# A three-part transformer head on eight cores: the first bias band loaded and cast later, relative embeddings in one load and one store, value bias added one split later

## The chip, the cores and the metric

The kernel runs on the 8 cores of one Trainium2 chip. Each core has a TensorE for matmuls (PE), a VectorE (DVE), a ScalarE (ACT), a GpSimd (POOL) and a SyncE (SP), which in this kernel issues every DMA. The metric is the time on the device of the slowest core, in microseconds (us). There is no exchange between cores: each computes its share of the output rows from inputs that all get.

## The reference

x is (2, 1024, 128). The layer runs attention A with a relative position bias, a routed block, attention B with a causal mask, and the routed block again. With two rows on its first axis and 16 experts the routed block has a capacity of 2 // 16 = 0 tokens, so all that is left of it is a layer norm with gain and shift. What is computed here, cut to what the change touches:

```python
scores = jnp.einsum('bhid,bhjd->bhij', q, k) / jnp.sqrt(jnp.float32(dk))
pos = jnp.arange(L)
rel_idx = pos[:, None] - pos[None, :] + (L - 1)
bias = rel_emb[:, rel_idx]
attn = jax.nn.softmax(scores + bias[None], axis=-1)
out = jnp.einsum('bhij,bhjd->bhid', attn, v)
return out.transpose(0, 2, 1, 3).reshape(B, L, D)
```

`q`, `k` and `v` are projections of a layer norm of x with biases bq, bk and bv; there are 16 heads of 8 columns. `rel_emb` has 511 columns per head while L is 1024, so an index beyond its end takes its last column: the bias is constant for all pairs of positions outside a corner of 511 diagonals. The result is added to x.

## The kernel before

A core takes one batch (cores 0 to 3 the first, 4 to 7 the second). All of attention A is computed for 1024 tokens, in 16 groups of work: 4 groups of 4 heads, times 4 chunks of 256 queries. `place_of(n)` gives chunk and head group of the n-th. A group is 16 steps (8 blocks of 128 keys, two heads r of a pair at a time); a step is two matmuls of `k2` by `q2` into one of three ring banks (L733), an exponential on ACT (L1022), and later the matmul of the probabilities with the values (L776). Each query row's maximum must be known before: scores are computed once more the other way round (L696) and reduced on DVE (L1214, L1221), `combine` gathers the maxima, POOL splits them into three bf16 parts (`split_maxima`), PE turns them (`maxima`, L709), and ACT writes them into the leading rows of `q2`, where the step's matmul subtracts them.

Float32 accuracy comes from bf16 parts: q and k are cut into three ("cast" on ACT, "remain" on DVE or POOL). For head group 0, PE places the parts into `k2` and `q2` (`akrows`, `aqrows`; ACT copies them out, L1009 and L1014). For the others SP stores the parts to DRAM (`store_rows`, L475) and loads them back in the layout of the heads (`load_k`, `load_q`).

The relative bias, less its saturated value, comes in two forms. `hankel` is a float32 table that DVE adds while it takes maxima (L1221); `load_bias` (L498) reads it from `rel_f_rows` with one shifted row per partition. `band_p` holds three bf16 parts of the same values, which PE adds to the ring banks by a matmul with the identity (`add_far_bias`, L757). For head group 0 `band` is loaded from `rel_f_rows` in float32 (`load_band`, L505) and cut on the core: cast on ACT, subtraction on POOL, cast, subtraction (`tcast`, `tremain`; L981, L1439). For the others POOL cuts `rel_d` (`split_relative`), SP stores the parts to `rel_p_rows` (L572) and `load_band_parts` (L515) loads the shifted rows.

The order on each engine is written out by hand. `program()` makes one list of items; every engine walks through it and does its part of each item, in that order, waiting on semaphores. Items that need a bank take the next of four banks (`work`) in turn, and PE waits until the holder before has been copied or used. SP has its own list: inputs, the pads and `rel_d`, `hankel`, `band`, the rows of group 1, then the rest, and later things as it walks through the program. A `warm` item is a run of matmuls whose results nobody reads.

The first step of the attention stage is the first L733 on PE. What stands ahead of it is called the head here: layer norm, the projections, the cuts, the 16 scores of the first group (`first` in `program()`), three scores of the second (`ahead`), `combine` and `maxima` of group 0.

## Time and profile before

| | |
|---|---|
| median of 3 runs | 335.29 us (334.06 to 339.69) |
| profiled execution | 335.79 us |
| its span, slowest core (3) | 334.0 us |
| spans of the eight cores | 325.5 to 334.0 us |
| PE busy | 291.3 us, 87% |
| DVE busy | 241.4 us, 72% |
| ACT busy | 219.3 us, 66% |
| POOL busy | 77.8 us, 23% |

The span runs from the first to the last instruction of the slowest core; the execution's time is 1.8 us more. Busy shares are means over the whole span, and the head is only its first eighth, so the change has to be read in the timelines of that part. A timeline row gives start, duration, line, operation, output and input; "[5.61 <-DMA ...]" says how long the engine had been idle and what ended it. A row of SP's queue shows when a transfer was issued and how long the issue took, not when it landed.

### The profile page before, as it was taken

How to read it: one execution, taken by the hardware profiler on the slowest of the kernel's cores; microseconds unless marked ns; L12 is line 12 of the kernel's file. 1: busy time of each engine (PE TensorE's matmuls, PEld its weight loads, DVE VectorE, ACT ScalarE, POOL GpSimd, SP SyncE). 2: the span in 40 equal slices, each digit the busy share in tenths (PEclk: the TensorE clock that was granted, in tenths of full speed). 3: DMA queues.
4: the chain of work that ended last, by engine and by line, in shares of the span. 5: the costliest groups of instructions: out<-in, count | busy, mean ns of one | idle time of the engine just before them, and what ended most of it. 6: DMA issues, size and time to landing. Idle time of an engine off the chain costs nothing.

```text
span 334.0 us, 8666 instructions; the slowest of 8 cores (325.5 to 334.0 us)
## 1 busy us (share of the span) xinstructions
PE 291.3 (87%) x3374; PEld 128.2 (38%) x3374; DVE 241.4 (72%) x599; ACT 219.3 (66%) x436; POOL 77.8 (23%) x172
## 2 busy tenths in 40 slices
PE   6866999989899989989889987988997799798982
PEld 2513233323233333324344342443542445255661
DVE  6562786988798799798888879889589231346772
ACT  4644265866777677676778967877777889503860
POOL 7212622094166011030604011113041000020000
PEclk9995599999999999998999999999999999999997
DMA  3292566678504000000121200000012000000000
GB/s 90 46 188 74 117 193 164 174 191 183 124 12 106 29 4 27 27 3 2 50 48 48 53 4 4 4 2 2 2 50 53 3 4 0 6 0 2 2 2 6
DMA packets 18782, 17.55 MB, mean 53 GB/s; under 512 B 2890, under 2 KB 15154, under 8 KB 18742
## 3 DMA queue, kind: packets, MB, share of 16 engines
q1 hardware_dynamic: 18742, 17.00, 21.2%
q8 instruction: 27, 0.44, 0.5%
q14 instruction: 13, 0.11, 0.1%
HBM read 12.76 MB, written 4.23 MB: 51 GB/s over the span
## 4 chain that ended last, share of the span: by engine, by line
PE 39%; DVE 23%; issue 16%; ACT 9%; POOL 6%; DMA 5%; SPq 0%; POOLq 0%; ACTq 0%; DVEq 0%
DVE row_max L1214 13%; PE work L776 10%; PE work L733 6%; PE work L696 6%; PE work L757 5%; ACT probs L1022 4%; DMA band<-rel_f_rows 3%; DVE minus_bmax L1324 2%; DVE work L1221 2%; PE work L861 2%; PE work L873 1%; POOL rstd L1418 1%; PE work L898 1%; DVE stats L1141 1%; DMA rel_f_rows<-rel_d 1%
## 5 line engine op out<-in xcount | busy, mean ns | idle before, releaser
L1022 ACT ACTIVATE probs<-work 128x512 f32<-128x512 f32 x256 | 140.6, 603 | 43.6 <-PE work L757 24.3
L1214 DVE TENSOR_REDUCE row_max<-work 128x1 f32<-128x512 f32 (+1 forms) x240 | 143.0, 631 | 31.9 <-PE work L696 31.4
L696 PE MATMUL work<-k,q 51*128 51x512 bf16 x256 | 83.1, 395 | 9.8 <-ACT k L1009 4.7
L733 PE MATMUL work<-q,k 51*128 51x256 bf16 x512 | 84.9, 274 | 1.5 <-ACT q L996 1.2
L776 PE MATMUL work<-probs,v_aug 128*9 128x256 f32 x1024 | 80.6, 384 | 3.1 <-ACT outT L1029 2.2
L733 PEld LDWEIGHTS work<-q,k 51*128 51x128 bf16 x512 | 28.9, 94 | 65.8 <-ACT probs L1022 29.7
L1324 DVE TENSOR_REDUCE minus_bmax<-work 128x1 f32<-128x256 f32 (+3 forms) x32 | 26.1, 818 | 16.7 <-PE work L852 12.4
L1221 DVE CUSTOM_DVE_ANT_1 work<-work,hankel 128x512 f32<-128x512 f32 (+2 forms) x48 | 26.6, 562 | 6.5 <-PE work L696 6.5
L696 PEld LDWEIGHTS work<-k,q 51*128 51x128 bf16 x256 | 22.3, 94 | 22.3 <-DVE row_max L1214 5.7
L1472 POOL TENSOR_TENSOR x<-x,att 128x64 f32<-128x64 f32 x15 | 4.8, 318 | 109.8 <-DVE att L1252 96.6
L776 PEld LDWEIGHTS work<-probs,v_aug 128*9 128x9 f32 x1024 | 16.3, 88 | 33.3 <-issue 17.7
L1418 POOL TENSOR_TENSOR rstd<-var_eps,minus_half 128x2 f32<-128x2 f32 (+2 forms) x14 | 10.4, 744 | 65.5 <-DVE var_eps L1151 54.2
L1085 ACT ACTIVATE xT<-work,minus_bmax 128x256 f32<-128x256 f32 (+3 forms) x16 | 12.7, 797 | 12.2 <-DVE minus_bmax L1324 12.1
L898 PE MATMUL work<-k2b 128*128 128x512 bf16 x65 | 19.1, 456 | 1.7 <-POOL k2b L1501 1.7
L851 PE MATMUL work<-k2b,q2b 128*128 128x512 bf16 (+1 forms) x48 | 14.2, 349 | 4.8 <-ACT xT L1085 2.3
L757 PE MATMUL work<-band_p,ident_b 64*64 64x512 bf16 (+1 forms) x288 | 18.0, 354 | 0.0
L1085 ACT ACTIVATE xT_keys<-work,minus_bmax 128x256 f32<-128x256 f32 (+3 forms) x16 | 12.8, 802 | 6.9 <-DVE minus_bmax L1324 6.4
L861 PE MATMUL work<-ident,xT_keys 128*128 128x128 f32 x80 | 11.9, 279 | 2.3 <-ACT xT L1085 1.4
L861 PE MATMUL work<-ident,xT 128*128 128x128 f32 x80 | 11.9, 280 | 1.0 <-ACT xT L1085 0.6
L898 PEld LDWEIGHTS work<-k2b 128*128 128x128 bf16 x65 | 7.1, 113 | 11.2 <-issue 4.9
L861 PEld LDWEIGHTS work<-ident,xT_keys 128*128 128x128 f32 x80 | 8.7, 141 | 5.1 <-ACT xT L1085 2.3
L861 PEld LDWEIGHTS work<-ident,xT 128*128 128x128 f32 x80 | 8.7, 141 | 4.0 <-ACT xT L1085 0.9
(164 smaller groups left out, 332.4 us busy)
## 6 DMA issues: line engine op xcount, KB each, us to landing
hankel<-rel_f_rows SPq DMA_DIRECT2D x4, 1024.0 KB, 10.5
band_p<-rel_p_rows SPq DMA_DIRECT2D x6, 432.0 KB, 6.8
q<-q_rows SPq DMA_DIRECT2D x14, 102.0 KB
k<-k_rows SPq DMA_DIRECT2D x6, 204.0 KB
kb_rows<-kq_parts SPq DMA_DIRECT2D x18, 64.0 KB, 2.0
k2b<-kb_rows SPq DMA_DIRECT2D x6, 192.0 KB, 3.4
k_rows<-parts SPq DMA_DIRECT2D x6, 128.0 KB
q_rows<-parts SPq DMA_DIRECT2D x6, 128.0 KB, 3.6
```

The source lines that it names most:

```text
L696: end(nc.tensor.matmul(ps[:, :], q2[rows, 2 * g + h // 2, q0:q0 + P], k2[rows, 2 * g + h // 2, HALF * kh:HALF * (kh + 1)], start=True, sto ...
L733: last = nc.tensor.matmul(dst[:, p], k2[rows, 2 * g + p, P * jb:P * (jb + 1)], q2[rows, 2 * g + p, W * c:W * (c + 1)], start=(p == 0), sto ...
L757: last = nc.tensor.matmul(dst[keys, :, 0:P * blocks], ident_b[mine, mine], band_p[g % 2][mine, :, part, at:at + P * blocks], start=False, ...
L776: last = nc.tensor.matmul(acc[32 * h:32 * h + VW, 0:W], v_aug[:, jb, GH * g + h, :], probs[at % BUFS][:, r, W * p:W * (p + 1)], start=(jb ...
L851: nc.tensor.matmul(ps[:, k0:k1], q2b[c % 2][:, p, :], k2b[:, p, k0:k1], start=True, stop=True)
L861: last = nc.tensor.transpose(ps[:, P * jb:P * (jb + 1)], probs_b[p % 2][:, P * jb:P * (jb + 1)], ident[:, :])
L898: nc.tensor.matmul(ring[i % RING][:, :], zeros[:, 0:P], zeros[:, 0:HALF], start=True, stop=True)
L1022: nc.scalar.activation(probs[at % BUFS][:, r, :], ring[s % RING][:, :], ACT.Exp).then_inc(exp_made, 1)
L1085: nc.scalar.activation(probs_b[p % 2][:, 0:keys], ps_of(unit)[:, 0:keys], ACT.Exp, bias=minus_bmax[:, c % 2, p:p + 1]).then_inc(unit_moved, 1)
L1214: last = nc.vector.tensor_reduce(maxima[:, kh:kh + 1], ps[:, 0:near], AX.X, ALU.max)
L1221: last = nc.vector.tensor_tensor_reduce(out=far, in0=far, in1=bias, scale=1.0, scalar=LOWEST, op0=ALU.add, op1=ALU.max, accum_out=maxima[: ...
L1324: nc.vector.tensor_reduce(minus_bmax[:, c % 2, p:p + 1], ps_of(unit)[:, 0:W * (c + 1)], AX.X, ALU.max, negate=True).then_inc(bmax_made, 1)
```

## The change

Four edits to what is loaded, stored and cast, and when:

1. `rel_emb` is kept with one head behind the other, not in two halves by the head's parity. One load brings `rel_sb` and one `rel_top` (two each before), and one store writes `rel_f_rows` (two before). `rel_p_rows` is laid out by head, so `load_band_parts` needs four transfers per group instead of two.
2. `load_band` is issued behind the row stores of group 1, not ahead of them.
3. The two casts of the first band (`tcast`) and its two subtractions (`tremain`) move back in the program: the first pair behind the second half of v, the second cast behind `q` 1, the second subtraction behind `combine` 0.
4. The value bias is added to x behind POOL's split for group 1 instead of group 0.

```diff
--- before.py
+++ after.py
@@ -155,10 +155,10 @@
     out += [("remain", "k0", 0), ("keysT", 1), ("cast", "k0", 1), ("remain", "k0", 1), ("remain", "q0", 0), ("cast", "q0", 1)]
     out += [("remain", "q0", 1), ("v", 0), ("k", 1), ("akrows", 0, 0), ("cast", "k1", 0), ("remain", "k1", 0)]
     out += [("aqrows", 0), ("akrows", 1, 0)] + first[:2] + [("cast", "k1", 1), ("remain", "k1", 1), ("aqrows", 1)]
-    out += [("tcast", 0), ("tremain", 0)] + first[2:5] + [("akrows", 0, 1)]
-    out += first[5:6] + [("akrows", 1, 1)] + first[6:8] + [("xT", 1)] + first[8:10] + [("v", 1), ("tcast", 1)]
-    out += [("tremain", 1)] + first[10:13]
-    out += [("q", 1)] + first[13:] + [("combine", 0)] + ahead + [("warm", 8), ("maxima", 0), ("warm", 3)]
+    out += first[2:5] + [("akrows", 0, 1)]
+    out += first[5:6] + [("akrows", 1, 1)] + first[6:8] + [("xT", 1)] + first[8:10] + [("v", 1)]
+    out += [("tcast", 0), ("tremain", 0)] + first[10:13]
+    out += [("q", 1), ("tcast", 1)] + first[13:] + [("combine", 0), ("tremain", 1)] + ahead + [("warm", 8), ("maxima", 0), ("warm", 3)]
     behind = []
     for n in range(NG):
         for jb in range(NB):
@@ -341,7 +341,7 @@
         m_rows = nc.dram_tensor("m_rows", (NG, 3, 2, 2, CB, P), BF16).ap()
         kb_rows = nc.dram_tensor("kb_rows", (CH - 1, H, ROWS, W), BF16).ap()
         rel_f_rows = nc.dram_tensor("rel_f_rows", (H, RPAD), F32).ap()
-        rel_p_rows = nc.dram_tensor("rel_p_rows", (2, PAIRS, 3, RPAD), BF16).ap()
+        rel_p_rows = nc.dram_tensor("rel_p_rows", (H, 3, RPAD), BF16).ap()
 
         x_loaded = [sem("x0_loaded"), sem("x1_loaded")]
         a_loaded = sem("a_loaded")
@@ -440,13 +440,10 @@
             tokens = x_in.rearrange("(t p) d -> p t d", p=P)
             for i in range(2):
                 sp.dma_start(x[:, 4 * i:4 * i + 4], tokens[:, 4 * i:4 * i + 4]).then_inc(x_loaded[i], 16)
-            for r in range(2):
-                here = slice(REL_ROWS // 2 * r, REL_ROWS // 2 * (r + 1))
-                sp.dma_start(rel_sb[here, :], bass.AP(rel.tensor, REL * r, [[2 * REL, PAIRS], [REL_COLS, REL // REL_COLS],
-                                                                            [1, REL_COLS]])).then_inc(rel_loaded, 16)
-                sp.dma_start(rel_top[here, :], bass.AP(rel.tensor, REL * r + REL - 1,
-                                                       [[2 * REL, PAIRS], [0, REL // REL_COLS], [1, 1]]))\
-                  .then_inc(rel_loaded, 16)
+            rel_rows = bass.AP(rel.tensor, 0, [[REL_COLS, REL_ROWS], [1, REL_COLS]])
+            sp.dma_start(rel_sb[:, :], rel_rows).then_inc(rel_loaded, 16)
+            sp.dma_start(rel_top[:, :], bass.AP(rel.tensor, REL - 1, [[REL, H], [0, REL // REL_COLS], [1, 1]]))\
+              .then_inc(rel_loaded, 16)
             for i, m in enumerate((wq, wk, wv)):
                 sp.dma_start(wA[:, i], m).then_inc(a_loaded, 16)
             for i, m in enumerate((bq, bk)):
@@ -512,9 +509,10 @@
 
                     sp.wait_ge(score_made, NS * (2 * g - 2))
                 for r in range(2):
-                    sp.dma_start(band_p[g % 2][TILE * r:TILE * (r + 1)].rearrange("k p j t -> k (p j) t"),
-                                 bass.AP(rel_p_rows.tensor, 3 * RPAD * (PAIRS * r + 2 * g),
-                                         [[1, TILE], [RPAD, 6], [1, BAND]])).then_inc(band_p_loaded[g % 2], 16)
+                    for p in range(2):
+                        sp.dma_start(band_p[g % 2][TILE * r:TILE * (r + 1), p],
+                                     bass.AP(rel_p_rows.tensor, 3 * RPAD * (GH * g + 2 * p + r),
+                                             [[1, TILE], [RPAD, 3], [1, BAND]])).then_inc(band_p_loaded[g % 2], 16)
 
             def turn_maxima(n):
 
@@ -548,21 +546,20 @@
 
             sp.wait_ge(ones_made, 3)
             sp.dma_start(rel_f_rows[:, REL:RPAD], rel_zeros[:, :]).then_inc(rel_padded, 16)
-            sp.dma_start(rel_p_rows.rearrange("r a j t -> (r a) j t")[:, :, REL:RPAD],
+            sp.dma_start(rel_p_rows[:, :, REL:RPAD],
                          zeros[0:H, 0:3 * (RPAD - REL)].rearrange("h (j r) -> h j r", j=3))\
               .then_inc(rel_padded, 16)
             sp.wait_ge(rel_split, 1)
-            for r in range(2):
-                sp.dma_start(bass.AP(rel_f_rows.tensor, RPAD * r, [[2 * RPAD, PAIRS], [REL_COLS, REL // REL_COLS], [1, REL_COLS]]),
-                             rel_d[REL_ROWS // 2 * r:REL_ROWS // 2 * (r + 1), :]).then_inc(rel_f_stored, 16)
+            sp.dma_start(bass.AP(rel_f_rows.tensor, 0, [[RPAD, H], [REL_COLS, REL // REL_COLS], [1, REL_COLS]]),
+                         rel_d[:, :]).then_inc(rel_f_stored, 16)
             sp.dma_start(q_rows[:, :, 0:LEAD].rearrange("g h i t -> (g h) i t"), zeros[0:H * LEAD]).then_inc(lead_stored, 16)
             sp.dma_start(k_rows[:, :, 0:LEAD].rearrange("g h i t -> (g h) i t"), ones[0:H * LEAD]).then_inc(lead_stored, 16)
             sp.wait_ge(rel_padded, 32)
-            sp.wait_ge(rel_f_stored, 32)
+            sp.wait_ge(rel_f_stored, 16)
             load_bias(0)
-            load_band()
             store_rows("q0_next", ("q0",), 1, 2, PIECES["q0"])
             store_rows("k_next", ("k0", "k1"), 1, 2, slice(0, T))
+            load_band()
             sp.wait_ge(lead_stored, 32)
             load_k(1)
             load_q(1, "q0", rows_loaded[1])
@@ -747,7 +744,7 @@
                         pe.wait_ge(band_cast, 2)
                         pe.wait_ge(band_left, 2)
                     else:
-                        pe.wait_ge(band_p_loaded[g % 2], 32 * (loads_of(g) - (g % 2 == 0)))
+                        pe.wait_ge(band_p_loaded[g % 2], 64 * (loads_of(g) - (g % 2 == 0)))
                 for part in range(3):
                     for half in range(2):
                         for r in range(2):
@@ -1514,7 +1511,7 @@
 
             def take_off_saturated():
 
-                pool.wait_ge(rel_loaded, 64)
+                pool.wait_ge(rel_loaded, 32)
                 nc.gpsimd.tensor_scalar(rel_d[:, :], rel_sb[:, :], rel_top[:, 0:1], None, ALU.subtract)\
                   .then_inc(rel_split, 1)
 
@@ -1540,7 +1537,7 @@
 
             def later_constants(n):
 
-                if n == 0:
+                if n == 1:
                     add_value_bias()
                 elif n == 2:
                     for name in rows_stored:
```

On ACT, in the head: before, with L981 the casts of the band, L1009 the copies of `k`, L942 the copy of v, L950 and L952 the moves of q's second half.

```order
L1014 ACTIVATE q<-work 128x512
L981 ACTIVATE band_p<-band 128x2x576
L1009 ACTIVATE k<-work,ones_below 128x512 x2
L922 ACTIVATE xT<-work 128x512
L942 ACTIVATE v_aug<-work 128x64x8
L981 ACTIVATE band_p<-band_rest 128x2x576
L950 ACTIVATE parts<-work,bias_q 128x512
L952 ACTIVATE qk_f<-work,bias_q 128x512
```

And now (every line number of this place is 3 lower):

```order
L1011 ACTIVATE q<-work 128x512
L1006 ACTIVATE k<-work,ones_below 128x512 x2
L919 ACTIVATE xT<-work 128x512
L939 ACTIVATE v_aug<-work 128x64x8
L978 ACTIVATE band_p<-band 128x2x576
L947 ACTIVATE parts<-work,bias_q 128x512
L949 ACTIVATE qk_f<-work,bias_q 128x512
L978 ACTIVATE band_p<-band_rest 128x2x576
```

The first cast has moved from ahead of two `k` copies, a move of x and the copy of v to behind them; the second is behind the moves of q.

On SP, from the store of `rel_d` to the first loads of rows: before,

```order
L556 DMA rel_f_rows<-rel_d 8x7x73 x2
L558 DMA q_rows<-k2b 16x3x1024
L559 DMA k_rows<-k2b 16x3x1024
L498 DMA hankel<-rel_f_rows 128x4x512
L505 DMA band<-rel_f_rows 64x2x576 x2
L475 DMA q_rows<-parts 4x8x512 x6
L475 DMA k_rows<-parts 4x8x1024 x6
L482 DMA k<-k_rows 51x2x1024 x2
```

and now:

```order
L553 DMA rel_f_rows<-rel_d 16x7x73
L555 DMA q_rows<-k2b 16x3x1024
L556 DMA k_rows<-k2b 16x3x1024
L495 DMA hankel<-rel_f_rows 128x4x512
L472 DMA q_rows<-parts 4x8x512 x6
L472 DMA k_rows<-parts 4x8x1024 x6
L502 DMA band<-rel_f_rows 64x2x576 x2
L479 DMA k<-k_rows 51x2x1024 x2
```

One store of `rel_d` instead of two, and the band behind the twelve row stores.

On POOL, around the split of the first maxima (L1456 to L1464 before, L1453 to L1461 now): before,

```order
L1439 TENSOR_TENSOR band_rest<-band,band_p 128x1152
L1439 TENSOR_TENSOR band_p<-band_rest,band_p 128x2x576
L1456 TENSOR_SCALAR mx_wide<-mx 128x2x4
L1458 TENSOR_TENSOR mx_rest<-mx,mx_wide 128x8
L1460 TENSOR_SCALAR mx_wide<-mx_rest 128x2x4
L1462 TENSOR_TENSOR mx_rest<-mx_rest,mx_wide 128x8
L1464 TENSOR_SCALAR mx_wide<-mx_rest 128x2x4
L1571 TENSOR_TENSOR x<-x,bias_v 128x1024
L1430 TENSOR_TENSOR rest<-qk_f,parts 128x512
L1430 TENSOR_TENSOR parts<-rest,parts 128x512
```

and now:

```order
L1436 TENSOR_TENSOR band_rest<-band,band_p 128x1152
L1453 TENSOR_SCALAR mx_wide<-mx 128x2x4
L1455 TENSOR_TENSOR mx_rest<-mx,mx_wide 128x8
L1457 TENSOR_SCALAR mx_wide<-mx_rest 128x2x4
L1459 TENSOR_TENSOR mx_rest<-mx_rest,mx_wide 128x8
L1461 TENSOR_SCALAR mx_wide<-mx_rest 128x2x4
L1436 TENSOR_TENSOR band_p<-band_rest,band_p 128x2x576
L1427 TENSOR_TENSOR rest<-qk_f,parts 128x512
L1427 TENSOR_TENSOR parts<-rest,parts 128x512
L1453 TENSOR_SCALAR mx_wide<-mx 128x2x4
```

The second subtraction of the band has gone behind the split, and the addition of the value bias (L1571 before) is no longer in this stretch.

## Rows read from the trace of the kernel before

**Rows 1.** Cores: span from first to last instruction, mean granted TensorE clock
```profile
...
core 2: 325.5 us, clock 0.983
core 3: 334.0 us, clock 0.963
core 4: 328.8 us, clock 0.986
...
```

**Rows 2.** Timeline of PE, core 3: start us, us, instruction [idle before <-releaser]
```profile
...
22.81 0.39 PE L696 MATMUL work<-k,q 51*128 51x512 bf16 x1
27.94 0.60 PE L696 MATMUL work<-k,q 51*128 51x512 bf16 x1 [4.74 <-ACT k L1009]
...
36.94 1.29 PE L696 MATMUL work<-k,q 51*128 51x512 bf16 x3 [0.45 <-ACT qk_f L952]
...
43.34 0.28 PE L733 MATMUL work<-q,k 51*128 51x256 bf16 x1
...
49.60 0.52 PE L757 MATMUL work<-band_p,ident_b 64*64 64x256 bf16 x12
...
```

**Rows 3.** Timeline of PE, core 2
```profile
...
24.88 0.39 PE L696 MATMUL work<-k,q 51*128 51x512 bf16 x1 [0.20 <-ACT k L1009]
...
29.97 0.39 PE L696 MATMUL work<-k,q 51*128 51x512 bf16 x1 [0.26 <-DVE row_max L1221]
...
34.93 0.28 PE L733 MATMUL work<-q,k 51*128 51x256 bf16 x1
...
```

**Rows 4.** Timeline of PE, core 4
```profile
...
34.76 0.85 PE L696 MATMUL work<-k,q 51*128 51x512 bf16 x3 [0.64 <-ACT qk_f L952]
...
38.87 0.28 PE L733 MATMUL work<-q,k 51*128 51x256 bf16 x1
...
```

**Rows 5.** Timeline of ACT, core 3
```profile
...
26.14 1.16 ACT L981 ACTIVATE band_p<-band 128x1152 bf16<-128x1152 f32 x1 [5.61 <-DMA band<-rel_f_rows]
...
32.65 0.60 ACT L942 ACTIVATE v_aug<-work 128x512 f32<-128x512 f32 x1 [2.43 <-PE work L650]
...
35.62 0.69 ACT L950 ACTIVATE parts<-work,bias_q 128x512 bf16<-128x512 f32 x1 [1.32 <-PE work L643]
...
```

**Rows 6.** Stretches, core 3: us, busy by engine, PEclk, DMA share, GB/s
```profile
...
24.00:26.00 2.00, 0.00 (x0) 0.00 (x0) 0.00 (x0) 0.00 (x0) 0.00 (x0) 1.00 0.50 122
26.00:28.00 2.00, 0.06 (x1) 0.06 (x1) 0.00 (x0) 1.86 (x3) 0.61 (x1) 0.54 0.27 98
...
```

**Rows 7.** Chain of waits in order of time, core 3: start us, us, what
```profile
...
6.54 0.48 POOL rel_d L1518
...
9.78 4.35 DMA rel_f_rows<-rel_d
...
15.34 10.78 DMA band<-rel_f_rows
...
```

**Rows 8.** DMA issues of 14.0 to 14.5 us, core 3: KB each, us to landing
```profile
...
hankel<-rel_f_rows SPq DMA_DIRECT2D x1, 1024.0 KB, 9.5
...
```

**Rows 9.** Timeline of SP's queue, core 3: start us, us, issues
```profile
...
3.45 0.67 SPq L445 DMA_DIRECT2D rel_sb<-in_L_attn_a_rel_emb  x1
...
9.02 1.39 SPq L556 DMA_DIRECT2D rel_f_rows<-rel_d  x2
...
14.21 0.38 SPq L498 DMA_DIRECT2D hankel<-rel_f_rows  x1
...
22.83 3.86 SPq L475 DMA_DIRECT2D k_rows<-parts  x6
31.91 0.76 SPq L482 DMA_DIRECT2D k<-k_rows  x2
...
```

**Rows 10.** Timeline of POOL, core 3
```profile
...
27.39 2.37 POOL L1439 TENSOR_TENSOR band_rest<-band,band_p 128x1152 f32<-128x1152 f32 x1 [6.64 <-ACT band_p L981]
...
38.55 0.28 POOL L1456 TENSOR_SCALAR mx_wide<-mx 128x8 bf16<-128x8 f32 x1 [1.80 <-DVE mx L1232]
...
40.03 2.35 POOL L1571 TENSOR_TENSOR x<-x,bias_v 128x1024 f32<-128x1024 f32 x1
...
```

## The prediction

> **What bounds the kernel now.** I read the cores first [rows 1]: the slowest of eight, core 3, sets the time, and the eight differ by 8.5 us. The timeline of PE shows where they part. On core 3 the first step of the attention stage (PE, L733) starts at 43.34 [rows 2]; on core 2 it starts at 34.93 [rows 3], on core 4 at 38.87 [rows 4]. From there to the end it is 334.0 - 43.34 = 290.7 us on core 3, 325.5 - 34.93 = 290.6 on core 2, 328.8 - 38.87 = 289.9 on core 4. So what lies behind that step takes one fixed time, and even a head that is 8.4 us shorter meets no new limit there. All parts of the change lie in the head, or can matter only through a wait behind it.
>
> In the head, ACT waits 5.61 us for the load of `band` before it can cast it at 26.14 [rows 5]. Queued behind that cast are its copies of the far half of `k`, which release banks, so PE dries up: its next score after the one at 22.81 starts at 27.94, behind 4.74 us of idleness [rows 2], and the granted clock goes from 1.00 in 24 to 26 us to 0.54 in the next two [rows 6], that is from 2.4 towards 1.2 GHz. The chain of waits says what the band load waits for [rows 7]: the store of `rel_f_rows` (4.35 us from its issue at 9.78), then the band's own 10.78 us. Most of these go to `hankel`, 1024 KB, issued at 14.21 [rows 9] and landed 9.5 us later [rows 8], at 23.7. The band (26.1) is 2.4 us later.
>
> **rel in one load and one store.** SP issues two loads fewer, 0.67 us each [rows 9]: 1.34. Of the two stores of `rel_d` (L556, from 9.02) the second, at 9.78, is gone: 0.76. The last store is then issued at 9.78 - 2.10 = 7.68; POOL has made `rel_d` at 6.54 + 0.48 = 7.02 [rows 7], so it doesn't hold it. With the same landing time (4.35; I have no reason to take core 3's away) it lands at 12.0, and `hankel` is issued at 12.1 instead of 14.21 and lands at 21.6. The bound from below is a gain of 0, if that landing was late for a reason that the issue time doesn't touch.
>
> **The band behind the row stores.** Between the landing of `hankel` (23.7) and that of the last row store (the load of `k` that waits for it is issued at 31.91 [rows 9]) lie 8.2 us, in which band, q rows and k rows all go through. I take the same three in a new order to need the same 8.2 us: the band lands at 21.6 + 8.2 = 29.8. On this choice most rests. In 26 to 28 us, with row stores alone under way, the DMA share is 0.27 [rows 6], about four of sixteen engines; if the band has parts on those four, it must queue for them. The Trainium skill (DMA: Bandwidth & Descriptors, "Why a DMA increments its semaphore by 16 and not by 1") has a copy run on the largest number of engines up to 16 that divides the slowest dimension of both sides: 4 for a store over 4 heads, 16 for the band's 64 partitions. The share agrees. As its section "Queues, rings and completion order" has each engine start descriptors in ring order, a quarter of the band waits for the last row store, which speaks against putting it last; without this rule the band could land at 27.7, which is rival 2. The stores have their data in time: the score at 22.81 stands behind matmuls that read the same parts.
>
> **The casts behind the values.** ACT no longer waits ahead of its `k` copies, so the score of 27.94 can follow that of 22.81 at once, at 23.2. At 2.4 GHz core 2 needs 34.93 - 24.88 = 10.05 us from that score to the first step [rows 3]: the floor is 33.3. Above it stands the new wait. ACT reaches the band cast behind the copy of v's second half; before, that copy ended 33.25 - 27.94 = 5.3 us behind the score [rows 2, 5], at 1.2 GHz, so now by 28.5 at the latest, and ACT waits to 29.8. Behind the cast stand the two moves of q's second half, which free the bank for the first score ahead of group 1: cast 1.16 [rows 5] to 31.0, moves 36.94 - 35.62 = 1.32 [rows 2, 5] to 32.3. From there core 3 took 43.34 - 36.94 = 6.40 to the first step, at 1.2 GHz [rows 2]; core 4 took 38.87 - 34.76 = 4.11 at 2.4 GHz [rows 4]. The first step starts at **38.7**, or at 36.4.
>
> POOL has a chain of its own: its first band subtraction (2.37 [rows 10]) stands ahead of the split of the maxima, 40.03 - 38.55 = 1.5. From 31.0 that gives 33.4 and 34.9; the matmuls of the maxima stand behind warm matmuls that end about then at 2.4 GHz and later at 1.2, so this chain adds at most some tenths. The second subtraction now stands behind the split and ends near 37.3; PE reads it 49.60 - 43.34 = 6.3 us behind the first step [rows 2], near 45.0. It costs nothing; were that cover gone, it would cost what it is late.
>
> Which clock? Core 2's last score of group 0 starts 29.97 - 24.88 = 5.1 us behind the first of this stretch [rows 3], so here near 28.3. PE is then idle to 32.3, less than 4 us against 4.74 before. Of the rows at either level that is nearest to the one in which the clock fell, so for the slowest core I take the value at 1.2 GHz.
>
> **Value bias behind the second split.** 2.35 us of POOL [rows 10] move from behind the first split to behind the second. The second subtraction takes their place, so the remainders of q1 keep theirs. The reader of the sum, the addition of the first attention rows, comes a whole group later. Cost 0; if it were late there, at most its 2.35. **band_p in four pieces:** two more issues per group, each about the 0.67 of L445 [rows 9], on an SP for which the stage doesn't wait: 0. What is queued behind them (k and q rows of later groups) is needed a group later; with no cover left it would cost 1.3 us a group.
>
> **The sum.** 43.34 - 38.7 = 4.6 us off core 3: the profiled execution of 335.79 (span 334.0) becomes 331.2. It was 0.5 above the median of the runs shown, so against that median the forecast is **330.7 us**. The other cores shrink by the same steps and stay below core 3.
>
> **Rivals.**
> 1. *The clock holds.* For it: PE's gap is shorter, and core 2, with small gaps in this stretch, ran it at full clock. The first step is at 36.4, 6.9 off: 328.4.
> 2. *The band doesn't queue.* It is issued behind the k rows, at 26.69 [rows 9] - 2.1 = 24.6, its second half at 25.3, and needs its 2.4 us: 27.7, first step 36.6 at 1.2 GHz, 6.7 off: 328.6. With the clock held too it nears the floor: 326. For it: twelve engines are free. Against it: the share of 0.27 says that four are full.
> 3. *The store isn't earlier.* The landing at 14.13 was core 3's own delay; all comes 2.1 later, first step 40.8: 332.8.
> 4. *The other side: the band as slow as before.* From 25.3 it takes its 10.78 again [rows 7] and lands at 36.1, since four engines work off the rows one behind the other. ACT hangs on it: 36.1 + 1.16 + 1.32 + 6.40 = 45.0, 1.6 later than now: 336.9. It decides from a landing at 34.5. Against it: those 10.78 were mostly `hankel`, which is over by then.
> 5. *Nothing comes of it*: another late transfer holds one of eight cores at its old head, 334 to 335.5.
>
> **Numbers.** Forecast 0.41 (329 to 332.5), rival 1 0.20, rival 2 0.12, rival 3 0.14, rival 4 0.08, rival 5 0.05. The range of 8 in 10 is **327.0 to 334.6**: from the middle of rivals 1 and 2 together up to the end of rival 3. A measurement of this kernel can tell about 2% from no change, below 328.6 or above 342.0. Below fall half of rivals 1 and 2 and a little of the forecast: faster 0.24. Slower would need a band that lands past 41: 0.03. Within: 0.73.
>
> **What the next profile would show.** Right: `hankel` issued about two us earlier; the `k` copies on ACT from 22 to 24 with no wait for a load; ACT waiting for the band behind v's copy, to 28 to 31; the first step at 34 to 39; still 290 to 292 us from it to the end. A granted clock of 1.00 from 28 to 40 us would be rival 1. A band that lands within 3.5 us of its issue would be rival 2. Wrong would be a band past 33, or a stretch behind the first step longer than 293, a cover that I took for safe.

## The result, and the profile after

The changed kernel takes **332.71 us** (median of 20 runs, 329.2 to 339.39) against 335.49 of the kernel before in the same runs (20, 333.92 to 340.93). The ratio is 0.9879, 95% interval 0.9849 to 0.9908: 1.2% faster, within the 2% that a measurement of this kernel can tell from no change. The forecast was 330.7, range 327.0 to 334.6. Eight of the twenty runs, in each of which some core's span was 332.5 us or more, are left out of the ratio (the median of the other twelve is 331.0), and no trace tells how many of them were disturbed from outside the kernel and how many held falls of the clock such as those below. The medians of all twenty, 332.71 and 335.49, lie 0.8% apart.

The profiled execution took 329.83 us. This is the view of cores, to be held against [rows 1]:

```profile
core 0: 326.9 us, clock 0.983
core 1: 327.1 us, clock 0.978
core 2: 328.0 us, clock 0.978
core 3: 327.5 us, clock 0.978
core 4: 326.8 us, clock 0.989
core 5: 325.1 us, clock 0.989
core 6: 326.6 us, clock 0.983
core 7: 325.3 us, clock 0.982
```

The cores now lie within 2.9 us of one another instead of 8.5. Read core by core on PE's timeline, the first step of the attention stage starts at 34.9 to 37.5 us, 36.3 in the mean of the eight; before it was 34.9 to 43.3 [rows 2, 3], 39.4 in the mean. From that step to the end it is 289.8 to 290.8 us, as before on seven of the eight cores (289.9 to 290.7; core 6 had 292.6). Apart from that core, the kernel is faster in its head and nowhere else.

Timeline of PE, core 2 of the changed kernel, the slowest (start us, us, instruction, idle before it and its releaser):

```profile
29.07 0.39 PE L693 MATMUL work<-k,q 51*128 51x512 bf16 x1 [0.26 <-DVE row_max L1218]
31.62 1.03 PE L693 MATMUL work<-k,q 51*128 51x512 bf16 x3 [2.16 <-ACT qk_f L949]
32.59 3.59 PE L895 MATMUL work<-k2b 128*128 128x512 bf16 x8
...
37.53 0.28 PE L730 MATMUL work<-q,k 51*128 51x256 bf16 x1
```

And ACT on the same core:

```profile
22.75 0.69 ACT L1006 ACTIVATE k<-work,ones_below 128x512 bf16<-128x512 f32 x1 [1.37 <-PE work L662]
23.82 0.69 ACT L1006 ACTIVATE k<-work,ones_below 128x512 bf16<-128x512 f32 x1 [0.39 <-PE work L662]
...
29.25 1.16 ACT L978 ACTIVATE band_p<-band 128x1152 bf16<-128x1152 f32 x1 [1.98 <-DMA band<-rel_f_rows]
30.32 0.67 ACT L947 ACTIVATE parts<-work,bias_q 128x512 bf16<-128x512 f32 x1
30.89 0.68 ACT L949 ACTIVATE qk_f<-work,bias_q 128x512 f32<-128x512 f32 x1
```

The `k` copies run at 22.75 and 23.82 and wait for PE alone; the wait of 5.61 us for the band [rows 5] is gone from their front. A wait of 1.98 us stands behind the values, and PE's gap of 4.74 us [rows 2] has become one of 2.16. The clock fell all the same, and the eight `warm` matmuls (L895) ahead of the first step took 3.59 us. POOL had split the maxima by 34.4 and PE reached their matmuls at 36.0, so some 1.6 us of this stretch went to matmuls that nobody reads. No run here made them fewer.

Stretches of core 2 (busy time and count of PE, PEld, DVE, ACT, POOL, then granted clock, DMA share, GB/s):

```profile
24.00:28.00 4.00, 3.78 (x21) 2.03 (x19) 3.69 (x11) 1.70 (x3) 0.00 (x0) 1.00 0.76 151
28.00:32.00 4.00, 1.58 (x7) 0.35 (x6) 3.19 (x13) 2.32 (x3) 1.51 (x1) 0.79 0.23 77
32.00:36.00 4.00, 4.00 (x12) 1.19 (x10) 2.02 (x5) 1.16 (x1) 3.66 (x7) 0.50 1.01 217
```

Where the band's landing comes from, the chain of waits of core 2 and SP's timeline say:

```profile
18.25 0.53 ACT parts L970
18.81 0.03 issue
18.84 0.58 SPq L472
...
22.72 0.67 SPq L502
23.40 0.04 issue
23.44 5.78 DMA band<-rel_f_rows
29.27 1.05 issue
```
```profile
10.39 0.38 SPq L495 DMA_DIRECT2D hankel<-rel_f_rows  x1
14.05 3.89 SPq L472 DMA_DIRECT2D q_rows<-parts  x6
18.84 3.84 SPq L472 DMA_DIRECT2D k_rows<-parts  x6
22.72 1.32 SPq L502 DMA_DIRECT2D band<-rel_f_rows  x2
24.72 0.70 SPq L479 DMA_DIRECT2D k<-k_rows  x2
```

SP issues the six stores of `k`'s rows from 18.84 on, when ACT has made the first cast of `k`'s second half (18.25), and needs 0.64 us for each. Only then comes the band, and it is on its way for 5.78 us. The load of `k`, which waits for the last row store to have landed, is issued at 24.72. So all rows were in DRAM 4.5 us **before** the band landed, and from 24.5 to 25.0 us the DMA share of this core is 0.00: the band, issued from 22.72 on, had no row store in front of it any more and yet didn't move. The traffic comes from 25.0 to about 28. On this core it did not stand behind the rows in a queue.

### The profile page after: what moved, and what is told of

It is laid out like the page before. It is cut to its first block, busy times and chain, and to the rows that moved or that the text cites. A ratio compares the mean times of both kernels' runs of the same rounds, so it can differ in the third digit from the quotient of the medians.

```text
span 328.0 us, 8669 instructions; the slowest of 8 cores (325.1 to 328.0 us)
## 1 busy us (share of the span) xinstructions
PE 287.6 (88%) x3374; PEld 127.1 (39%) x3374; DVE 240.9 (73%) x599; ACT 219.0 (67%) x436; POOL 77.7 (24%) x172
## 4 chain that ended last, share of the span: by engine, by line
PE 38%; DVE 24%; issue 17%; ACT 10%; POOL 5%; DMA 3%; SPq 1%; POOLq 0%; ACTq 0%; DVEq 0%
DVE row_max L1211 14%; PE work L773 10%; PE work L730 6%; PE work L693 5%; PE work L754 5%; ACT probs L1019 4%; DVE minus_bmax L1321 2%; DVE work L1218 2%; PE work L858 2%; DMA band<-rel_f_rows 2%; PE work L870 2%; DMA x<-in_L_attn_a_x 2%; PE work L895 1%; DVE stats L1138 1%; SPq L472 1%
## 5 line engine op out<-in xcount | busy, mean ns | idle before, releaser
L693 PE MATMUL work<-k,q 51*128 51x512 bf16 x256 | 81.5, 387 | 7.0 <-ACT qk_f L949 2.2
L730 PEld LDWEIGHTS work<-q,k 51*128 51x128 bf16 x512 | 28.9, 94 | 65.6 <-issue 30.3
L1321 DVE TENSOR_REDUCE minus_bmax<-work 128x1 f32<-128x256 f32 (+3 forms) x32 | 26.1, 817 | 16.7 <-PE work L849 12.4
L895 PE MATMUL work<-k2b 128*128 128x512 bf16 x65 | 19.3, 459 | 1.7 <-POOL k2b L1498 1.7
L895 PEld LDWEIGHTS work<-k2b 128*128 128x128 bf16 x65 | 7.2, 114 | 11.9 <-issue 5.8
## 6 DMA issues: line engine op xcount, KB each, us to landing
hankel<-rel_f_rows SPq DMA_DIRECT2D x4, 1024.0 KB, 10.8
```

The source lines that it names most:

```text
L693: end(nc.tensor.matmul(ps[:, :], q2[rows, 2 * g + h // 2, q0:q0 + P], k2[rows, 2 * g + h // 2, HALF * kh:HALF * (kh + 1)], start=True, sto ...
L730: last = nc.tensor.matmul(dst[:, p], k2[rows, 2 * g + p, P * jb:P * (jb + 1)], q2[rows, 2 * g + p, W * c:W * (c + 1)], start=(p == 0), sto ...
L895: nc.tensor.matmul(ring[i % RING][:, :], zeros[:, 0:P], zeros[:, 0:HALF], start=True, stop=True)
L1321: nc.vector.tensor_reduce(minus_bmax[:, c % 2, p:p + 1], ps_of(unit)[:, 0:W * (c + 1)], AX.X, ALU.max, negate=True).then_inc(bmax_made, 1)
```

## The experiments

Beside the time and its ratio I give a second figure where it helps, the **core mean**: the spans of all eight cores, averaged over the runs that count for the ratio. The time of a run is that of its slowest core; the core mean shows a shift of all cores more finely. It was 330.5 for the kernel before in the first group of four experiments, 331.8 in the second, 331.0 and 331.2 in the last two. For the changed kernel it was 327.0, and 326.5 when it was measured again, so that half a microsecond between two measurements means little.

### The parts of the change, one undone at a time

**The band first again** (the changed kernel, one line moved back):

```diff
             load_bias(0)
+            load_band()
             store_rows("q0_next", ("q0",), 1, 2, PIECES["q0"])
             store_rows("k_next", ("k0", "k1"), 1, 2, slice(0, T))
-            load_band()
```

> The changed kernel with its loads in the old order on SP: the band issued ahead of the row stores. Casts, rel and value bias as in the change. Theory A (the gain came from moving the casts on ACT; the late issue of the band only costs): the band lands at 22 to 25 us, before ACT reaches its cast at about 26, ACT does not wait for it, and the first attention step starts at 33.5 to 35.5 instead of 34.9 to 37.5: 1.5 to 3 us faster than the changed kernel, ratio to the kernel before about 0.980. Theory B (the row stores had to go first, because what is loaded behind them is needed): the first step is no earlier, or an engine waits for rows of group 1 behind it; ratio 0.988 or more.

Measured: 332.15 us, ratio 0.9867 (0.9826 to 0.9907), core mean 325.5. ACT casts the band at 26.2 to 27.7 and waits for it on no core, the clock stays at 1.00 from 28 to 40 us, and seven of eight first steps come at 33.0 to 33.5 us, the floor of the prediction (33.3). Yet the slowest core is no faster, for behind the head there is something new. Core 7, PE, and its chain of waits:

```profile
43.98 0.37 PE L693 MATMUL work<-k,q 51*128 51x512 bf16 x1 [2.65 <-DMA q<-q_rows]
```
```profile
23.19 6.24 DMA k_rows<-parts
...
30.78 13.07 DMA q<-q_rows
43.85 0.14 issue
43.98 0.37 PE work L693
```

The scores of the second head group wait for `q`'s rows, four cores of eight do so (0.78 to 2.65 us), and on three of them the clock falls around that wait. The spans of these four from the first step on are 291.2 to 294.8 us. The load of `q` goes out at 30.3 on core 7, where the rows are stored beside `hankel` and the band; in the changed kernel it was issued at 25.5 on core 2, and no core waits for it. So the later band does buy something, earlier rows, and the change trades one against the other: against the band first it costs 1.6 us in the core mean and nothing on the slowest core. (Core 6 had a fall of the clock at 64 to 72 us without any such wait, and 292.7 us behind its first step; of such falls more below.)

**The casts of the band at their old places** (band late, casts ahead of the `k` copies):

```diff
-    out += first[2:5] + [("akrows", 0, 1)]
+    out += [("tcast", 0), ("tremain", 0)] + first[2:5] + [("akrows", 0, 1)]
...
-    out += [("tcast", 0), ("tremain", 0)] + first[10:13]
-    out += [("q", 1), ("tcast", 1)] + first[13:] + [("combine", 0), ("tremain", 1)] + ahead
+    out += [("tremain", 1)] + first[10:13]
+    out += [("q", 1)] + first[13:] + [("combine", 0)] + ahead
```

> The changed kernel with the casts and subtractions of the band at their old places in the program, the band still issued last. Theory A: ACT waits from about 21 to 29 for the band, eight us instead of 5.6, and the first step is at 29 + 17.2 = 46 us: slower than the kernel before by 2 to 3 us, ratio 1.007. Theory B (the gain came from the order of transfers and from rel): the first step is still earlier than 43 and the ratio is under 1.0.

Measured: 338.91 us, ratio 1.0104 (1.0052 to 1.0155), core mean 335.1. ACT on core 7:

```profile
19.84 0.60 ACT L1011 ACTIVATE q<-work 128x512 bf16<-128x512 f32 x1 [0.43 <-PE work L675]
28.93 1.16 ACT L978 ACTIVATE band_p<-band 128x1152 bf16<-128x1152 f32 x1 [8.49 <-DMA band<-rel_f_rows]
```

ACT waits 7.6 to 8.5 us for the band, the clock is at 0.50 from 28 to 36 us on all cores and to 40 on seven, the first steps come at 43.3 to 46.0. Putting the band behind the rows without moving its casts costs 1%, with rel's gain already in it; moving the casts is worth 8 us of core mean (335.1 to 327.0) once the band is late.

**rel as before, everything else changed** (two loads and two stores of rel and the band's parts in two pieces; the order of the band, the casts and the value bias is that of the change):

```diff
-            sp.dma_start(rel_sb[:, :], rel_rows).then_inc(rel_loaded, 16)
+            for r in range(2):
+                here = slice(REL_ROWS // 2 * r, REL_ROWS // 2 * (r + 1))
+                sp.dma_start(rel_sb[here, :], ...).then_inc(rel_loaded, 16)
...
```

> The kernel before with the late band, the late casts and the late value bias, but with rel in two loads and two stores. By the prediction's sum all comes 2.1 us later: hankel issued at 12, band landing at 31, first step 2 us later, ratio 0.994. By the changed kernel's chain of waits, where the row stores wait for their casts on ACT and not for a transfer, the band is issued at the same 22 to 23.5 and lands at the same 28 to 29.5 although hankel lands 2 us later: first step within 0.5 us of the changed kernel, ratio 0.988 or 0.989.

Measured: 334.3 us, ratio 0.9919 (0.9879 to 0.9959), core mean 327.7. On seven cores `hankel` is issued at 11.7 to 12.4 instead of 9.7 to 10.8, the band at 21.8 to 22.2 as in the changed kernel (21.6 to 22.7), and it is cast at 28.1 to 30.3 instead of 27.6 to 29.5. About 1.7 us of earlier `hankel` became 0.6 us of core mean, a difference hardly clear of the noise: SP waits for ACT's cast of `k` ahead of the last row stores, and so of the band, in both. What it is worth shows behind the band's issue: from issue to landing the band took 4.8 to 6.5 us over all eight cores (median of its two halves; mean 6.0) where the changed kernel has 4.7 to 6.2 (mean 5.3), and the loads of `k` went out at 25.6 to 27.0 instead of 23.6 to 25.5. The ratio lies between the two that were expected.

**Value bias behind the first split again:**

```diff
-                if n == 1:
+                if n == 0:
                     add_value_bias()
```

> The changed kernel with the value bias added behind the first split again. If its place costs nothing: the ratio of the changed kernel, 0.988, first step at the same time. If it holds up the second subtraction of the band or the remainders of q1 on POOL: both come 2.35 us later, which is still ahead of their readers, so again no change; only a wait of PE for band_p behind the first step, or of ACT for q1, would show otherwise, with at most 2.35 us.

Measured: 329.98 us, ratio 0.985 (0.9798 to 0.9902), core mean 326.8. Its place costs nothing that can be seen.

### The clock and the band's transit

These four ran on a chip on which the kernel before took 339.7 us, so its core mean of 331.8 is the base. That core mean is 1.3 us above the first group's, but the time 4.3 us, so the ratios of this group look better than the kernels are.

**Ten warm matmuls in PE's gap** (the changed kernel):

```diff
-    ... first[13:] + [("combine", 0), ("tremain", 1)] + ahead
+    ... first[13:] + [("warm", 10), ("combine", 0), ("tremain", 1)] + ahead
```

> The changed kernel with ten warm matmuls on TensorE between the last score of group 0 and the first score ahead of group 1, where core 2 of the changed kernel was idle for 2.16 us and its clock then fell to 0.50. Nothing else differs, so the band's landing should not move (band cast at 28 to 29.5, first step as far behind it as the clock says). Theory 'the clock costs the rest': the granted clock stays at 1.00 from 24 to 40 us, the first step comes 6.4 us behind the band cast instead of 7.4 to 8.3, at 34.0 to 36.0 on all cores, and the slowest core is 1.5 to 2 us faster: a median of 330.5 to 331.5 beside 332.7 for the changed kernel. Theory 'the gap is only the sign of the wait for the moves of q': the first step stays within 0.5 us of 8.0 behind the cast whatever the clock, and the time is the changed kernel's within 0.5 us. If the warm matmuls themselves come out ahead of the moves, they cost up to 2 us: 334.

Measured: 333.23 us, ratio 0.9759 (0.9689 to 0.9829), core mean 327.0. The head did what the first theory says. PE, core 2:

```profile
30.19 2.33 PE L895 MATMUL work<-k2b 128*128 128x512 bf16 x10
32.46 0.60 PE L693 MATMUL work<-k,q 51*128 51x512 bf16 x3
32.99 1.90 PE L895 MATMUL work<-k2b 128*128 128x512 bf16 x8
...
35.80 0.28 PE L730 MATMUL work<-q,k 51*128 51x256 bf16 x1
```

With nearly the same band (cast at 29.23) the eight warm matmuls take 1.90 us instead of 3.59 and the first step comes 6.6 us behind the cast instead of 8.3: the half clock costs the head 1.7 us. But the slowest core gained nothing (its time came to 333.23, not to the 330.5 to 331.5 of that theory): on cores 1, 2, 5, 6, 7 the stretch behind the first step took 291.8 to 295.5 us. On three of them, 2, 6 and 7, the clock falls between 52 and 80; on 1 and 5 it doesn't, and why their stretches were 1.8 and 2.6 us over 290 stays open. Stretches of core 2, then of core 4, where it holds:

```profile
48.00:52.00 4.00, 3.37 (x38) 0.98 (x35) 2.38 (x5) 2.68 (x6) 0.91 (x1) 1.00 0.97 193
52.00:56.00 4.00, 3.82 (x29) 1.23 (x22) 2.62 (x8) 2.50 (x6) 0.00 (x0) 0.63 0.35 95
```
```profile
48.00:52.00 4.00, 3.36 (x40) 0.99 (x32) 2.34 (x6) 3.28 (x7) 0.31 (x1) 1.00 0.87 212
52.00:56.00 4.00, 3.82 (x42) 1.22 (x38) 3.62 (x11) 2.94 (x6) 0.32 (x1) 1.00 0.22 74
```

Both cores did nearly the same work in 48 to 52 with the same busy time of PE (3.37 and 3.36 us of 4), and both had waited 0.61 us for ACT's copy of the maxima into `q` at the start of the second group. On one the clock falls, on the other it doesn't. Core 2 has another fall at 68 to 80. One such fall adds some 3 us to the stretch behind the first step, two add 5 to 6.

**SP waits for the band before the loads of k and q:**

```diff
             load_band()
+            sp.wait_ge(band_loaded, 32)
             sp.wait_ge(lead_stored, 32)
             load_k(1)
```

> The changed kernel in which SP waits for the band to land before it issues the loads of k and q of group 1, so that the band has the DMA engines to itself from 24.7 us on. In the changed kernel all row stores had landed by 24.7, the band only at 29.2, 5.8 us behind its issue. Theory A1, these loads beside it stretch it: it lands in 3 to 4 us from its issue, at 26 to 27, and ScalarE waits under 0.5 us for it. Theory A2, the transit is the band's own (its count and shape of descriptors behind the tail of the row stores): it lands at 28 to 29.5 as before, while the load of k is issued 4.5 us later, at 29 to 29.5. In both cases the first scores of the second head group wait for k and q: by the experiment with the band first, cores whose load of k is issued past 29 have a tail of 291 to 295 when the first step is at 33.5, and none when the first step is at 37 or later. So under A1 a slowest core of 326 to 328 with the tail up to 293; under A2 first steps at 36 to 38 and a total within 1 us of the changed kernel.

Measured: 334.9 us from two runs, too few for a time; only the trace is used. Chain of waits of core 2:

```profile
21.88 0.67 SPq L502
22.60 5.85 DMA band<-rel_f_rows
28.46 0.28 SPq L479
```

With no load beside it the band takes 5.85 us where it took 5.78; over the eight cores (median of the halves) it takes 5.0 us in the mean against 5.3. So the loads beside it are not what makes it slow, and theory A2 holds for the landing. Of the total nothing can be said, since two cores had falls of the clock at 52 and 68 as above; one of them, core 4, had waited 0.99 us for `q`'s rows, with its load of `k` issued at 28.8.

**The band between q's rows and k's rows:**

```diff
             store_rows("q0_next", ("q0",), 1, 2, PIECES["q0"])
+            load_band()
             store_rows("k_next", ("k0", "k1"), 1, 2, slice(0, T))
-            load_band()
```

> The changed kernel with the load of band issued between the store of q's rows and the stores of k's rows. Theory A, the band's late landing in the changed kernel is SP's issue (12 stores of k rows held by ScalarE's casts, up to 22.7 us) and then a transit of its own: the band is issued some 4 us earlier, at 18 to 19, and lands at 24 to 26, so ScalarE casts it at 26.2 to 27.0 with no wait or one under 0.5 us; the k rows share the DMA engines with it and land later, with the load of k issued at 26 to 28 instead of 24.6; first step at 33 to 34.5, tail 290 on all cores unless the load of k is issued past 29, and 328.5 to 330 in all. Theory B, what passes through the queues between hankel and the last row needs the same 8 us in any order: the band at 26 to 27, rows at 29.5 as with the band first, and tails of 292 to 295 on the cores with late rows: 332.

Measured: 333.74 us, ratio 0.9815 (0.9763 to 0.9866), core mean 327.2. The band is issued at 17.0 to 18.6 and needs 5.0 us in the median of its two halves on core 0 (4.7 to 6.1 on the eight), with `hankel` still under way when it starts; ACT waits for it on no core, and six of eight first steps come at 33.0 to 33.4. That is theory A for the band. The loads of `k` went out at 26.8 to 30.0, and three cores waited 1.7 to 3.5 us for `q`'s rows, to 43 to 45 us, one of them with its load of `k` issued at 27.6, a time that I had called safe: theory B's tail. Three others (3, 5 and 6) had falls of the clock at 52 or 68 without a wait for rows, and 292.6 to 295.5 us behind the first step. Core 5, the slowest, also had the clock at 0.50 from 24 to 28 us and its first step at 37.3.

**The band in the middle and the ten warm matmuls**, that is the last diff and the one with `("warm", 10)` together:

> Both edits: the load of band between the q rows and the k rows, and the ten warm matmuls. Where the band no longer holds ScalarE, the gap that the warm matmuls fill is gone, and they cost up to 2.2 us (ten at some 0.22 us each at the full clock) behind the last score of group 0: if TensorE is what sets the head then, the first step is 0 to 2 us later than with the band in the middle alone, 34 to 36; if the moves of q set it, nothing. Theory A gives 329 to 331.5, theory B 332 to 333.

Measured: 333.16 us, ratio 0.9777 (0.972 to 0.9834), core mean 327.0. The warm matmuls put the first step from 33.1 to 34.1; four cores wait for `q`'s rows.

### The late rows: three engines

In the run with the band first, the DMA share was 0.20, close to three sixteenths (0.19), in two of the microseconds behind the loads of `k`'s and `q`'s rows (core 7; SP was at the next `hankel` then, whose issue took 2.95 us):

```profile
31.50:33.50 2.00, 1.61 (x12) 0.54 (x11) 1.76 (x5) 0.59 (x1) 1.83 (x4) 1.00 0.20 70
```

Each of these loads writes 51 partitions. The Trainium skill (DMA: Bandwidth & Descriptors, "Why a DMA increments its semaphore by 16 and not by 1") lets a copy use the largest number of engines up to 16 that divides the slowest dimension of both sides: 3 for 51, 16 for 48. The share of 0.20 agrees for 51.

```diff
+    for lo, hi in ((0, 48), (48, FULL_ROWS)) if g == 1 else ((0, FULL_ROWS),):
-        sp.dma_start(k2[TILE * r:TILE * r + FULL_ROWS, 2 * g:2 * g + 2, :], src[r][0:FULL_ROWS])
+        sp.dma_start(k2[TILE * r + lo:TILE * r + hi, 2 * g:2 * g + 2, :], src[r][lo:hi])
...
-    pe.wait_ge(rows_loaded[g], 64)
+    pe.wait_ge(rows_loaded[g], 128 if g == 1 else 64)
```

and the same for `q`. First with the band first:

> The kernel with the band loaded first (the early order of before in the changed kernel), and the loads of k's and q's rows of the second head group each split into a load of 48 partitions and one of 3, which this time may go to 16 engines and 3. With the band first and no split, core 7 issued these loads at 29.5 to 31.5, the DMA share was 0.20 in 31.5 to 33.5 us with them alone under way (three of sixteen engines), q landed at 43.85, TensorE waited 2.65 us for it at 43.98, and its clock fell. Theory 'three engines': the share rises well above 0.2 in the two us behind the issue, q's rows land before 38, no core waits for them at 41 to 44, and no core's clock falls at 44; first steps stay at 33 to 34. The tail is then 290 on cores without a later fall of the clock, 293 to 296 where one comes at 52 or 68; mean of the cores' spans 324 to 325, against 325.5 with the band first and 327 for the changed kernel, median 329 to 331. Theory 'the rows are late by their issue and the traffic, not by the number of engines': q still lands past 41 on the cores whose load is issued past 29, tails of 294 there, and times as with the band first.

Measured: 330.35 us, ratio 0.9858 (0.9817 to 0.9898), core mean 324.5. Core 7, whose load of `k` goes out at 28.88:

```profile
30.00:32.00 2.00, 1.66 (x8) 0.59 (x7) 1.97 (x6) 1.00 (x1) 1.30 (x6) 1.00 0.75 209
```

The share is 0.75 where it was 0.20, the next `hankel`'s issue behind it takes 0.38 us, and no core waits for `q`'s rows any more, though two cores issue their load of `k` at 29.9 and 30.7, later than any that waited before. The theory of three engines holds. Then with the band in the middle, in two measurements:

> The kernel with the band between q's and k's rows, with the same split. Four of its cores had their clock fall at 44 behind a wait for q's rows. With the split no wait at 41 to 44; first steps 33 to 34, tails 290 to 291 except where the clock falls at 52 or 68; median 2 us below that of the band in the middle without the split. If three engines are not the cause, no difference between them.

> The kernel with the band between q's and k's rows and the split loads once more, in five rounds, since its first measurement had three undisturbed runs alone. If the short head stays and falls of the clock behind it come on one core in eight or fewer: mean of the cores' spans 324 to 325, but the slowest of eight takes the full 3 to 6 us of such a fall, so a median of 328 to 331 and 0.978 to 0.988 of before, no better than level with the changed kernel (0.984 to 0.988) by its median. If the falls at 48 to 72 come with a head at full clock in most cores, as they did in four cores of eight with the warm matmuls in the gap, the mean is 326 or more and the median 331 to 333.

Measured: 330.54 us, ratio 0.9798 (0.9697 to 0.9899), core mean 324.0; and 329.88 us, ratio 0.9784 (0.9725 to 0.9844), core mean 324.7. The profile of the first of the two:

```profile
core 0: 323.0 us, clock 0.997
core 1: 328.6 us, clock 0.977
core 2: 323.1 us, clock 0.995
```

Seven cores took 322.9 to 323.3 us, and one the 5.6 us of two falls of the clock, at 52 and at 68. In the profile of the second measurement five cores had such falls; it was the worst of the five executions that count there (core mean 326.1, the others 323.8 to 324.6).

**The changed kernel once more**, in the same group as the split loads with the band first and the first of the two measurements with the band in the middle:

> The changed kernel unaltered, on the same chip and in the same rounds as the two others, so that they can be compared: 0.985 to 0.99 of before. Its first steps come at 35 to 37.5 behind a clock that falls in 28 to 36 us on most cores, and then no core's clock falls again at 44 to 76, as in its first profile; if falls at 52 or 68 come here too, they are not tied to a head at full clock.

Measured: 329.61 us, ratio 0.9842 (0.9809 to 0.9875), core mean 326.5. On two cores the clock held through the head (first steps at 34.6 and 34.8, spans 325.2 and 324.7), behind gaps of 2.07 and 2.08 us; on no core did it fall at 44 to 76.

So the kernel with the band in the middle and split loads is 2.4 us better in the core mean than the changed kernel (324.0 and 326.5 in the same group), and 0.4 to 1.0% better against before in its ratio (0.978 and 0.980 against 0.984 and 0.988), with intervals that overlap or nearly touch. By the core mean it is level with the split loads and the band first (324.0 and 324.7 against 324.5), and these two are the best that ran; by the time of the slowest core it isn't shown to beat the changed kernel, whose median in the same group was 329.61 against 330.54. Most of what its head gains is lost again on the slowest core: the slowest core's span was 327.1 and 327.3 us in the mean of the runs, some 3 above the core mean, against 327.8 for the changed kernel in the same group.

**What stays open** is why the clock falls at 52 or 68 on some cores. Counted over all fourteen profiles, without the falls that carry on from a wait for rows, the clock fell between 48 and 80 us on 23 of 112 cores. It fell there on none of 16 in the two profiles of the changed kernel, but on 2 of 8 in the experiment with the value bias alone put back, whose head is the same, and one of those two had had its head at half clock; and on core 6 of the kernel before. In the six profiles with the first step near 33 or 34 it did on 12 of 48 cores, in the other eight on 11 of 64. That does not tie these falls to a short head. The small gap in front of the fall is the same on cores with and without it. The Trainium skill (TensorE: Matmul & The Clock Gate, "Part 1: The HAM clock gate") has the gate judge activity on a window that runs free of the program, which would make the fall a matter of phase; no run here shows the window. Filling that gap with warm matmuls wasn't tried, since the banks that they would write are in use there.

## Why the prediction was right, and where it wasn't

**The view of what bounds: right.** The head decided, and 289.8 to 290.8 us followed. But "one fixed time" was read from three cores; core 6 of the same trace took 292.6 us, with a fall of the clock at 68. And "even a head that is 8.4 us shorter meets no new limit there" failed as a rule. It rested on core 2 alone, with a first step at 34.93, on which the load of `k` went out at 28.4. With the step at 33.0 to 33.5 and that load at 29.1 to 29.8, four cores waited for rows. The changed kernel escaped this with its rows early (loads of `k` from 23.6 to 25.5) and its first steps later.

**rel: the term was too big.** 2.10 us off core 3 were forecast. Its step from 14.21 to 10.80 is larger, as that core's late landing did not come again; on the others it was some 1.7. Of this at most 0.6 us reach the end (core mean, 327.7 against 327.0), since between `hankel` and the band SP waits for ACT's cast of `k`. `hankel` was issued at 9.7 to 10.8, not 12.1: there I kept core 3's 4.35 us landing as a property. It is a delay that comes on single cores (`hankel` was issued at 13.3 on core 2 with the band in the middle, at 13.0 on core 4 with the value bias put back) and did not come in this profile: that part of core 3's gain was luck.

**The band's queueing: the step that failed.** I took "the same three in a new order to need the same 8.2 us" behind `hankel`, and a quarter of the band to wait for the last row store. On core 2 `hankel` landed 8.7 us behind its issue, at 19.1, and the band at 29.2: 10.1 us, not 8.2, and the last row 4.5 us ahead of it. What set it was SP, which can issue the band only behind twelve row stores, the last six held by ACT's cast of `k` at 18.25 (22.72), and a transit of 5.8 us from the issue of its second half, with or without loads beside it. The landing of 29.8 came out nearly right (27.6 to 29.5 as cast) because `hankel`'s landing was 2.5 us too late in the sum (21.6) and what follows it 1.9 too short. The ring-order rule that I had drawn on (the Trainium skill, DMA: Bandwidth & Descriptors, "Queues, rings and completion order") did not decide here: by 24.7 no row store was left to stand behind, and the band landed at 29.2. That the same 8.2 us would do came near only because two errors met. Rival 2's 2.4 us from issue to landing fell by the same runs; it was read where the band followed `hankel` and was moved along with it.

**Casts behind the values: right.** `k` copies without a wait, the score following at once, ACT at the band about 27.3 and waiting for it, the moves of `q` behind it. Undone, it costs 8 us of core mean.

**The clock: right.** It fell on all eight cores of the profile, behind gaps of 1.68 to 2.89 us (2.16 on core 2), which are shorter than what I had taken for ground enough (just under 4 us). From the first score ahead to the first step core 2 took 37.53 - 31.62 = 5.9 us against the 6.40 of the sum, as the clock fell during the stretch. Where it held it was 3.9 (cores 2 and 7 of the changed kernel's second profile, against the 4.11 of the sum), and 35.80 - 32.46 = 3.3 with ten warm matmuls ahead of it. So the fall was no certainty: on those two cores the clock held behind gaps of 2.07 and 2.08 us, longer than the 1.68 of core 7, behind which it had fallen. Rival 1's mechanism was sound for the head and not for the time: in the run with the warm matmuls what the clock held in the head was lost to falls behind it on some cores.

**Value bias and band_p in four pieces:** no cost seen; the first is measured, the second only within the sum.

**The sum.** Core 3 went from 43.34 to 37.03, 6.3 us instead of 4.6: 1.0 from the earlier band, 0.6 from the clock's partial fall, 0.1 from the moves. POOL's chain stayed covered: its split of the maxima ends at 34.4 on core 2, and PE is at its warm matmuls to 36.0. Core 3's 327.5 and the slowest core's 328.0 stand against a forecast of 329.4 for the span. The median of 332.71 is 2.0 above the forecast of 330.7 and inside its range; in the twelve runs of the ratio it was 331.0. The profiled execution, at 329.83, was the second fastest of the twenty, so its trace does not show what made the others longer: in fourteen of the twenty some core took 329 us or more, and of those there is no trace. "Slower" stayed out, as the band never landed past 33 where the casts were late.

## What to carry to other kernels

Ask of a transfer three things apart: when its issuing engine gets to it, how many engines it runs on, and how long its own shape takes on an empty machine; a sum of transfers that "need the same time in any order" hides all three. When a head is shortened, look at what was loaded during the wait that is taken away: here the rows of the second head group became late at once, and 48 + 3 partitions instead of 51 put them right. And where the time is the slowest of eight cores, a gain in seven counts for little if a chance event on one costs as much: watch the mean of the cores to see whether an edit works, and the slowest to see whether it pays.

## What the runs showed of the hardware that I had not expected

- The clock fell after a gap of 2.16 us of PE, and behind one of 1.68 us on core 7; it held behind gaps of 2.07 and 2.08 us in another execution. In the attention stage it fell after 0.61 us on one core and not on another with nearly the same work. Falls at 52 and at 68 us add some 3 us each to the stretch behind the first step (292.6 to 294.0 with one, 295.5 with both, against 290); falls at 140 to 160 us add almost nothing (290.5 against 290.0).
- The loads of 51 partitions ran at a DMA share of 0.20 and 70 GB/s; as 48 + 3 partitions at 0.75 and 209 GB/s.
- The band's two halves of 288 KB needed 4.7 to 6.2 us from issue to landing (median of the two) on the cores of the changed kernel and 9.7 to 11.4 right behind `hankel` in the kernel before. With no load of rows beside them it was 4.5 to 5.5.
- SP spent 0.64 us on each row store, so twelve of them hold back whatever stands behind them by 7.7 us (3.89 and 3.84 on core 2).
